# Attention and fp4 FFN, one core: projections of q and k in every second slot, v in slots 5, 9, 13 and 17 through bank 6, FFN tiles from slots 3 and 19

## The chip, the cores and the metric

One Trainium2 chip; the kernel runs on one of its cores, in one launch. The time is the device time in microseconds (us). Before the change three runs gave 3791.27 us as the median (3786.3 to 3795.46). Durations in this document come from one profiled execution, whose own time was 3785.51 us. Engines: PE is TensorE (PEld its weight loads), DVE is VectorE, ACT is ScalarE, POOL is GpSimd, SP is the engine that issues the DMAs here (SPq is its queue).

## What is computed

Eight sequences of 1024 tokens with 256 channels go through one transformer layer. In f32:

```
x = x + attn(layernorm(x))        # 16 heads of 64, causal softmax, rope on q and k
x = x + ffn(layernorm(x))         # 256 -> 704 -> 256

attn: proj = x @ W_in.T + b_in; q, k = rope(q), rope(k)
      att = softmax(mask(q k^T / 8)); y = att v; return y @ W_out.T + b_out
ffn:  fp4_linear(a, w) = quant(a) @ quant(w).T   # blocks of 16: scale = max|a| / 6, E2M1 grid
      h = silu(fp4_linear(x, w_gate)) * fp4_linear(x, w_up); return fp4_linear(h, w_down)
```

Every weight and most activations are held as two parts (high and low) of the fast f32 form of TensorE, and each product is three matmuls (helper `three`, lines 651 to 653).

## The kernel before, in words

**Steps and slots.** The work is cut into 32 steps: 8 sequences (b) times 4 groups (g) of four heads. A step has 32 score units (`unit`: head pair p, query block i of 128 rows, head e of the pair), and unit u is worked on from slot u. A step covers slots 0 to 36; slots 32 to 36 run together with slots 0 to 4 of the next step, so one step takes 32 slots of time. In this document a slot 33 of a step is called slot 1 of the next. The score width grows with i: 128 keys for u%16 = 0 or 1, up to 1024 for u%16 = 14 or 15. Steps 0 to 3 (b = 0) have no FFN and prepare its weights instead ("weights steps"); the others also carry two FFN tiles of 128 tokens of the sequence before (streams 0 and 1). The last step of each sequence (g = 3, `s.last`) also normalises the next sequence and transposes it (ln pieces). Eight FFN tiles of the last sequence are left for a tail on four streams.

**Order of work.** The order on every engine is written out by hand: `steps` runs over the slots and in each calls the engine's parts in a fixed order, and every engine executes its own instructions in that order. In a slot:

- PE: `scores` (q k^T of unit u, lines 740 to 743), `pv` (probabilities times v, every fourth slot from 7, line 773), `transposes` of the probabilities of unit u-2 (line 756), `ffn` (transposes xt and ht, gate and up matmuls gu, down matmul dn), `fill` (projection pieces qk and v, ln pieces), `proj` (output projection).
- DVE: `maximum` of unit u (1083), `inverse` of u-1 (1091), `qkv` (rope products of the qk piece of the slot before, 1049), `y_part` (1099), `ffn` (1139, 1146, 1151, 1155), `proj` (residual add, 1062), `ffn_chains` (layernorm and quantisation of an FFN tile, 1004 to 1014 and 1110 to 1120), `ln`.
- ACT: `y_part`, `exp` (902), `ffn` (936, 937, 942), `pt_copies` (925), `fill` (v copy 878, rope 867).
- POOL: `rope` (1251 adds, 1256 subtracts for the low part), `normalise` (1265), `ffn` (1277, 1279).
- SP: its DMAs and waits stand in the order of `one` in the sync block; `place` issues 24 DMAs that put roped q and k into the operand tiles.

**Chain of a unit.** Scores of u, then maximum, exp, inverse (one slot later on DVE), normalise, transposes at slot u+2, copy to SBUF, product with v. Scores of u need exp of u-2, because two score buffers alternate (PSUM banks 0 and 1, 2 and 3). Two banks (4, 5) alternate for the transposes. Bank 6 (`filler`) serves pv, the output projection and the ln pieces; bank 7 serves the FFN.

**Places of the pieces before.** qk pieces (6 matmuls of 512 columns) of p=1 in slots 0 to 3 and of p=0 in slots 16 to 19, into banks 1 and 3, which the score buffers use as well. v pieces (12 matmuls of 256 columns) in slots 5, 6, 7, 8, into banks 1, 3, 1, 7. FFN streams start at slots 6 and 20 with offsets `XT_SLOT` 3, `GU_SLOT` 4, 6, 7, 9, `HT_SLOT` 14, 15, `DN_SLOT` 16; the quantisation of x (nine operations, "qx") runs at offsets 0 to 2, that of the hidden tile ("qh") at 10 to 13. Output projections in slots 25, 29, 1 and 4.

**Waits that matter.** `scores` of u = 8 wait for the ACT copy of v piece 2 (bank 1); `fw` and the first xt wait for v piece 3 (bank 7). The first FFN load of a sequence is issued by SP at the end of the last step, after three stores of `mid`. The tail is a loop of two rounds on the engines (`Fori(0, 2)`).

## Time and profile before

| what | value |
|---|---|
| median of 3 runs | 3791.27 us (3786.3 to 3795.46) |
| profiled execution, its own time | 3785.51 us |
| its span, first to last instruction | 3783.7 us |
| PE, PEld busy | 84%, 69% |
| DVE, ACT, POOL busy | 68%, 51%, 46% |
| mean granted clock of TensorE | 0.94 |

The span is cut by the kernel's own structure: about 75 us of preparation, 4 weights steps of 96 us, 28 steps with FFN of 110 to 118 us, and a tail of about 150 us. A busy share is a mean over these. What paces a slot is read in the timeline of that slot: the bracket behind an instruction gives how long its engine was idle before it and what released it. An idle engine costs time only if the work it then does is what the next slot waits for.

### The profile page before, as it was taken

The page shows a single profiled execution, that of the slowest core. Times are in us where ns is not written, and L with a number is a line of the kernel's source. Part 1 is how long each engine was busy: PE and PEld are TensorE (multiplying, and loading weights), DVE is VectorE, ACT ScalarE, POOL GpSimd, SP SyncE. Part 2 cuts the span into 40 slices and gives each one's busy share as a digit, 9 for nine tenths or more (in the row PEclk, how much of TensorE's full clock was granted, in tenths as well). Part 3 has the DMA queues.
Part 4 walks back from the last instruction along what each step waited for, and adds up shares of the span by engine and source line. Part 5 has one row for each costly group of instructions (what it writes and reads, how often), then busy time and mean ns, then how long its engine had stood idle before and what let it go on. Part 6 is the DMA issues. An engine that isn't in the chain of part 4 may idle for free.

```text
span 3783.7 us, 76003 instructions
## 1 busy us (share of the span) xinstructions
PE 3193.0 (84%) x21879; PEld 2598.9 (69%) x21879; DVE 2579.9 (68%) x5148; ACT 1931.0 (51%) x4758; POOL 1755.5 (46%) x1952
## 2 busy tenths in 40 slices
PE   4888888888888888988898888898888888888865
PEld 3666677776777677776677767777677776777654
DVE  4556666776666767677666776767676776666767
ACT  3555555554555455555455555555555555555431
POOL 4444444454445444445444445444444444444531
PEclk8999899999999999999999999999999999999987
DMA  7333332233332333233332333233333233333320
GB/s 238 91 94 105 104 99 76 79 104 95 81 92 78 94 107 79 79 86 92 103 95 78 83 92 101 74 93 91 93 94 82 75 109 91 84 81 87 89 71 17
DMA packets 226651, 345.74 MB, mean 91 GB/s; under 512 B 56720, under 2 KB 101776, under 8 KB 226320
## 3 DMA queue, kind: packets, MB, share of 16 engines
q1 hardware_dynamic: 226320, 342.07, 33.0%
q8 instruction: 117, 1.92, 0.2%
q14 instruction: 214, 1.75, 0.2%
HBM read 112.21 MB, written 25.17 MB: 36 GB/s over the span
## 4 chain that ended last, share of the span: by engine, by line
PE 47%; DVE 27%; issue 12%; POOL 4%; ACT 4%; SPq 3%; DMA 1%; DVEq 1%; ACTq 1%; POOLq 0%
PE ps L756 9%; PE ps L773 8%; PE ps L651 7%; PE ps L653 7%; PE ps L652 7%; DVE nmax L1083 7%; DVE rot L1049 4%; PE ps L740 4%; PE ps L741 4%; POOL arena L1265 2%; DVE fstats L1004 2%; ACT arena L925 2%; DVE h L1014 2%; DVE qtmp L1120 1%; DVE qtmp L1012 1%
## 5 line engine op out<-in xcount | busy, mean ns | idle before, releaser
L1265 POOL TENSOR_SCALAR arena<-arena,rinv 128x128 f32<-128x128 f32 (+7 forms) x1029 | 782.9, 761 | 1759.2 <-DVE rinv L1091 1757.9
L902 ACT ACTIVATE arena<-ps,nmax 128x128 f32<-128x128 f32 (+7 forms) x1029 | 764.6, 743 | 1402.1 <-DVE nmax L1083 1396.7
L1083 DVE TENSOR_REDUCE nmax<-ps 128x1 f32<-128x128 f32 (+7 forms) x1029 | 770.0, 748 | 480.8 <-PE ps L743 473.7
L756 PE MATMUL ps<-identf,arena 128*128 128x128 f32 x4612 | 747.1, 288 | 251.8 <-POOL arena L1265 140.2
L925 ACT COPY arena<-ps 128x512 f32<-128x512 f32 (+3 forms) x1539 | 693.0, 485 | 123.4 <-PE ps L773 92.4
L756 PEld LDWEIGHTS ps<-identf,arena 128*128 128x128 f32 x4612 | 508.7, 144 | 355.0 <-issue 165.7
L740 PE MATMUL ps<-kh,qs 128*128 128x384 f32 (+5 forms) x1541 | 569.6, 371 | 105.5 <-ACT v L878 70.1
L773 PE MATMUL ps<-arena,v 128*64 128x256 f32 (+1 forms) x5120 | 559.1, 365 | 0.0
L741 PE MATMUL ps<-kl,qs 128*128 128x384 f32 (+5 forms) x1541 | 540.5, 352 | 0.0
L773 PEld LDWEIGHTS ps<-arena,v 128*64 128x64 f32 x5120 | 346.8, 137 | 167.4 <-issue 3.0
L1251 POOL TENSOR_TENSOR rot<-rot 128x512 f32<-128x512 f32 x263 | 358.1, 1362 | 91.3 <-DVE rot L1049 91.3
L740 PEld LDWEIGHTS ps<-kh,qs 128*128 128x128 f32 x1541 | 303.4, 197 | 129.9 <-ACT v L878 72.7
L1256 POOL TENSOR_TENSOR rot<-rot 128x512 fp32r<-128x512 f32 x260 | 340.7, 1311 | 0.5
L741 PEld LDWEIGHTS ps<-kl,qs 128*128 128x128 f32 x1541 | 304.2, 197 | 17.3
L743 PE MATMUL ps<-mask_t,identb 128*128 128x128 bf16 x1029 | 242.7, 236 | 0.0
L651 PE MATMUL ps<-xT,w_in 128*128 128x512 f32 x528 | 231.7, 439 | 2.6 <-DMA w_in<-win_split 1.3
L743 PEld LDWEIGHTS ps<-mask_t,identb 128*128 128x128 bf16 x1029 | 101.6, 99 | 167.6 <-issue 151.0
L653 PE MATMUL ps<-xT,w_in 128*128 128x512 f32 x528 | 209.1, 396 | 0.0
L652 PE MATMUL ps<-xT,w_in 128*128 128x512 f32 x528 | 208.6, 395 | 0.0
L1049 DVE SCALAR_TENSOR_TENSOR rot<-ps,bqk_t,sin_t 128x512 f32<-128x512 f32 x264 | 194.7, 737 | 16.3 <-DMA kl<-rot 11.8
L902 ACT ACTIVATION_READ_ACCUMULATOR arena<-ps,nmax 128x1 f32 x1029 | 200.3, 195 | 0.0
L1062 DVE TENSOR_TENSOR resid<-ps,resid 128x512 f32<-128x512 f32 x128 | 88.5, 692 | 162.4 <-PE ps L653 162.4
(222 smaller groups left out, 6225.1 us busy)
## 6 DMA issues: line engine op xcount, KB each, us to landing
qs<-rot SPq DMA_DIRECT2D x1040, 64.0 KB, 2.0
kh<-rot SPq DMA_DIRECT2D x1040, 64.0 KB, 2.0
kl<-rot SPq DMA_DIRECT2D x1040, 64.0 KB, 2.0
w_in<-win_split SPq DMA_DIRECT2D x65, 512.0 KB, 3.7
w_v<-wv_split SPq DMA_DIRECT2D x33, 512.0 KB, 3.3
w_out<-wout_split SPq DMA_DIRECT2D x33, 512.0 KB, 3.8
resid<-in_x SPq DMA_DIRECT2D x9, 1024.0 KB, 5.4
mid<-resid SPq DMA_DIRECT2D x32, 256.0 KB, 2.3
```

The lines of the kernel that those rows point to most:

```text
L651: pe.matmul(dst, lhs(0), rhs(0), start=first, stop=False)
L652: pe.matmul(dst, lhs(0), rhs(1), start=False, stop=False)
L653: return pe.matmul(dst, lhs(1), rhs(0), start=False, stop=last)
L740: pe.matmul(dst, lhs, kh[:, hh, keys], start=True, stop=False)
L741: mm = pe.matmul(dst, lhs, kl[:, hh, keys], start=False, stop=not last)
L756: mm = pe.transpose(ps[:, 4 + tg % 2, j * P:(j + 1) * P], prob(u, (j0 + j) * P, P), identf[:, :])
L773: mm = pe.matmul(ps[HD * e:HD * (e + 1), 6, q0:QB], v[:, j, (2 * p + e) * HD:(2 * p + e + 1) * HD], pt(PT_SLOT[c] + j, e)[:, q0:QB], start ...
L902: act.activation(prob(u, 0, w).rearrange("p (c k) -> p c k", k=chunk), src, ACT.Exp, bias=nmax[:, u % STATS:u % STATS + 1], scale=1.0, acc ...
L925: act.copy(pt_dst(u, j0, nj), ps[:, 4 + tg % 2, 0:nj * P].rearrange("p (j q) -> p j q", q=P)).then_inc(pt_ok, 1)
L1083: dve.tensor_reduce(nmax[:, u % STATS:u % STATS + 1], ps[:, b0:b0 + w // chunk, 0:chunk], axis=AX.XY, op=ALU.max, negate=True).then_inc(ma ...
L1251: pool.tensor_tensor(r[:, 2 * ab], r[:, 2 * ab], r[:, 2 * ab + 1], (ALU.add, ALU.subtract)[ab]).then_inc(rope_add, 1)
L1265: pool.tensor_scalar(pr, pr, rinv[:, u % STATS:u % STATS + 1], 1.0, ALU.mult, ALU.mult).then_inc(prob_ok, 1)
```

## The change

q and k pieces go to offsets 0, 2, 4, 6 of each half step, the v pieces to slots 5, 9, 13, 17 through bank 6, and the FFN tiles start at slots 3 and 19 with other offsets. The waits on bank 6 become one wait on the user before, from a table. Streams' first slots of the tail that the last step has already run are skipped, and the tail's loop is written out. In the last step of a sequence SP loads the first two ln chunks earlier, before `place(…, 1, 0)`, and stores chunk 0 of `mid` before `place(…, 0, 1)`.

```diff
-XT_SLOT, GU_SLOT, HT_SLOT, DN_SLOT = 3, (4, 6, 7, 9), (14, 15), 16
-FFN0 = (6, 20)
+XT_SLOT, GU_SLOT, HT_SLOT, DN_SLOT = 3, (4, 6, 8, 10), (15, 16), 17
+FFN0 = (3, 19)
-for _kind, _at in (("ln", (-1, -1, -1, 0)), ("qx", (0, 0, 0, 1, 1, 1, 2, 2, 2)), ("qh", (10, 10, 10, 10, 11, 11, 12, 12, 13))):
+for _kind, _at in (("ln", (-1, -1, -1, 0)), ("qx", (0, 0, 0, 1, 1, 1, 2, 2, 2)), ("qh", (11, 11, 11, 12, 12, 12, 13, 13, 13))):
-V_SLOT = (5, 6, 7, 8)
-ROPE_ADD, ROPE_LO = ((2, 3), (4, 5)), ((5, 6), (7, 8))
-ROPE_HI = ((3, 4), (5, 6))
+QK_AT = (0, 2, 4, 6)
+V_SLOT = (5, 9, 13, 17)
+ROPE_ADD, ROPE_LO = ((3, 4), (7, 8)), ((5, 6), (9, 10))
+ROPE_HI = ((4, 5), (8, 9))
-def v_bank(k):
-    return (1, 3, 1, 7)[k]
-LN_STAT, LN_NORM = (7, 9, 11, 13), (8, 10, 12, 14)
-LN_SLOT = (8, 12, 13, 16)
+LN_STAT, LN_NORM = (7, 9, 13, 15), (8, 10, 14, 16)
+LN_SLOT = (10, 12, 17, 18)
+BANK6 = {}
+for _last in (False, True):
+    _users = [(PV_SLOT + 4 * k, 0, "pv", k) for k in range(NBLOCK)]
+    _users += [(at, 1, "v", k) for k, at in enumerate(V_SLOT)]
+    _users += [(at, 2, "ln", k) for k, at in enumerate(LN_SLOT) if _last]
+    _users += [(at, 3, "proj", k) for k, at in enumerate(PROJ_SLOT)]
+    _users.sort()
+    for _before, _user in zip([(0, 0, None, 0)] + _users, _users):
+        BANK6[(_last, *_user[2:])] = _before[2:]
+        def begun(k, j, at):
+            return (k, j) == (0, 0) and at + FFN0[0] <= SLOTS - UNITS
+        def bank6_free(eng, s, kind, k):      # in place of the count of users before the slot
+            before, at = BANK6[(s.last, kind, k)]
+            if before == "pv":
+                eng.wait_ge(y_lo, NBLOCK * s.n + at + 1)
+            elif before == "v":
+                eng.wait_ge(v_ok, 4 * s.n + at + 1)
+            elif before == "ln":
+                eng.wait_ge(ln_lo, LN_CHUNKS * (s.b + 1) + at + 1)
+            elif before == "proj":
+                eng.wait_ge(proj_add, 4 * (s.n + 1) + at + 1)
+            else:
+                eng.wait_ge(proj_add, 4 * (s.n + 1))
 sync:
                 if s.last:
+                    sp.wait_ge(rope_mul, 4 * s.qkv(1) + 2)
+                    settle(sp)
+                    for k in range(2):
+                        ln_load((s.b + 1) % B, k)
+                place(s.qkv(1), 1, 0)
+                if s.last:
                     sp.wait_ge(rope_mul, 4 * s.qkv(1) + 4)
                     settle(sp)
-                    for k in range(LN_CHUNKS):
+                    for k in range(2, LN_CHUNKS):
                         ln_load((s.b + 1) % B, k)
-                place(s.qkv(1), 1, 0)
...
+                if s.last:
+                    mid_store(s, 0)
                 place(s.qkv(0), 0, 1)
                 if s.last:
-                    for c in range(3):
+                    for c in (1, 2):
                         mid_store(s, c)
 tensor:
             def v_piece(s, k):
-                bank = ps[:, v_bank(k), :]
+                bank = filler
...
-                if k < 2:
-                    pe.wait_ge(rope_mul, 4 * s.qkv(1) + k + 3)
-                elif k == 2:
-                    pe.wait_ge(v_ok, 4 * s.n + 1)
+                bank6_free(pe, s, "v", k)
-                    if 0 <= slot - QKV0[p] < 4:
-                        qk_piece(s.qkv(p), slot - QKV0[p], s.row(p))
+                    if slot - QKV0[p] in QK_AT:
+                        qk_piece(s.qkv(p), QK_AT.index(slot - QKV0[p]), s.row(p))
             def scores:
-                if u == 8:
-                    pe.wait_ge(v_ok, 4 * s.n + 3)
+                if u in (8, 9):
+                    pe.wait_ge(rope_mul, 4 * s.qkv(1) + u - 5)
             def fw, def ffn:
-                            pe.wait_ge(v_ok, 4 * s.n + 4)
-                    if slot == FFN0[0] + XT_SLOT:
-                        pe.wait_ge(v_ok, 4 * s.n + 4)
 tail, on PE, ACT, DVE and POOL alike:
-            with pe.Fori(0, 2) as j:
+            for j in range(2):
                 for slot in range(-1, TAIL_SLOTS):
                     for k, stream in enumerate(tail):
-                        ffn_piece(stream, tail_count(k, j), slot - FFN0_TAIL[k])
+                        if not begun(k, j, slot - FFN0_TAIL[k]):
+                            ffn_piece(stream, tail_count(k, j), slot - FFN0_TAIL[k])
```

The ACT copy of a v piece reads `filler` as well, DVE's `qkv` follows `QK_AT` one slot behind, and SP's weight loads and `place` calls keep their order.

## Rows read from the trace of the kernel before

**Rows 1.** The page's first part: busy us (share of the span) and instructions.
```profile
PE 3193.0 (84%) x21879; PEld 2598.9 (69%) x21879; DVE 2579.9 (68%) x5148; ACT 1931.0 (51%) x4758; POOL 1755.5 (46%) x1952
```
**Rows 2.** Windows: start:end, us, busy per engine (instructions), PE's granted clock, DMA share, GB/s.
```profile
563.78:673.99 110.21, 96.24 (x679) 78.47 (x678) 75.36 (x149) 58.94 (x147) 51.79 (x58) 0.97 0.31 82
784.22:902.04 117.82, 101.57 (x695) 82.97 (x694) 87.10 (x181) 61.14 (x151) 59.59 (x66) 0.94 0.34 93
85.00:181.00 96.00, 81.43 (x574) 63.62 (x573) 55.19 (x110) 53.81 (x132) 45.33 (x48) 0.96 0.34 92
3640.00:3783.00 143.00, 73.67 (x400) 65.26 (x400) 103.39 (x221) 23.11 (x56) 28.97 (x40) 0.71 0.08 25
```
**Rows 3.** Windows inside the step from 563.78: slot 7, slots 20 and 21, slot 22.
```profile
589.90:596.00 6.10, 3.43 (x29) 2.58 (x27) 4.42 (x9) 3.13 (x8) 4.22 (x6) 1.00 0.24 70
633.60:638.90 5.30, 2.47 (x17) 1.56 (x16) 5.16 (x12) 2.22 (x6) 2.78 (x4) 1.00 0.00 2
638.90:646.20 7.30, 5.60 (x27) 4.98 (x27) 5.15 (x12) 2.73 (x8) 4.16 (x6) 0.53 0.00 0
```
**Rows 4.** Timeline, slots 30 to 8: start us, us, engine, instruction, [idle before <-releaser].
```profile
552.06 0.88 PE L756 MATMUL ps<-identf,arena 128*128 128x128 f32 x6 [0.50 <-ACT arena L925]
554.34 0.88 PE L756 MATMUL ps<-identf,arena 128*128 128x128 f32 x6 [0.53 <-ACT arena L925]
561.66 0.89 DVE L1007 TENSOR_TENSOR h<-h,fstats 128x704 f32<-128x704 f32 x1
562.47 1.22 DVE L1083 TENSOR_REDUCE nmax<-ps 128x1 f32<-128x1024 f32 x1
565.45 1.09 PE L756 MATMUL ps<-identf,arena 128*128 128x128 f32 x8 [1.19 <-ACT arena L925]
595.99 0.41 PE L740 MATMUL ps<-kh,qs 128*128 128x320 f32 x1 [2.67 <-ACT v L878]
600.91 0.33 PE L785 MATMUL ps<-identf,qtmp 128*128 128x128 f32 x1 [1.02 <-DVE qtmp L1014]
```
**Rows 5.** Timeline, slot 2 of the step after the last: the ht transposes.
```profile
3624.86 0.65 PE L808 MATMUL ps<-identf,h 128*128 128x128 f32 x4 [1.16 <-DVE h L1014]
```
**Rows 6.** Groups of instructions, kept apart by shape: busy us, mean ns | idle before.
```profile
L1049 DVE SCALAR_TENSOR_TENSOR rot<-ps,bqk_t,sin_t 128x512 f32<-128x512 f32 x264 | 194.7, 737 | 16.3 <-DMA kl<-rot 11.8
L1083 DVE TENSOR_REDUCE nmax<-ps 128x1 f32<-128x640 f32 x128 | 105.0, 820 | 44.3 <-PE ps L743 43.5
L1265 POOL TENSOR_SCALAR arena<-arena,rinv 128x512 f32<-128x512 f32 x128 | 94.5, 738 | 160.4 <-DVE rinv L1091 160.4
L1251 POOL TENSOR_TENSOR rot<-rot 128x512 f32<-128x512 f32 x263 | 358.1, 1362 | 91.3 <-DVE rot L1049 91.3
L1008 DVE TENSOR_SCALAR qtmp<-qtmp 128x256 int32<-128x256 int32 x58 | 54.4, 939 | 2.0
L1013 DVE TENSOR_TENSOR qtmp<-qtmp 128x256 f32<-128x256 f32 x58 | 48.5, 836 | 2.0
```
**Rows 7.** One line's durations, min/median/max ns: an operation of the quantisation of x.
```profile
L1013 DVE TENSOR_TENSOR qtmp<-qtmp x58: 424/611/1405, 488.8 to 3719.7; 128x256 f32<-128x256 f32 x58
L1008 DVE TENSOR_SCALAR qtmp<-qtmp x58: 293/673/1257, 484.1 to 3716.6; 128x256 int32<-128x256 int32 x58
```
**Rows 8.** Timeline of slot 19: an operation of DVE and one of POOL at the same time.
```profile
629.31 1.84 POOL L1251 TENSOR_TENSOR rot<-rot 128x512 f32<-128x512 f32 x1 [0.85 <-DVE rot L1049]
630.06 1.84 DVE L1013 TENSOR_TENSOR h<-h,qtmp 128x704 f32<-128x704 f32 x1
```
**Rows 9.** Timeline of SP and PE, slot 2 after a sequence's last step.
```profile
909.98 0.28 PE L740 MATMUL ps<-kh,qs 128*128 128x256 f32 x1
912.52 1.79 SPq L525 DMA_DIRECT2D mid<-resid  x3
914.85 0.38 SPq L513 DMA_DIRECT2D xf<-mid  x1
```
**Rows 10.** The page's last part, DMA issues: count, KB each, median us to landing.
```profile
xf<-mid SPq DMA_DIRECT2D x60, 128.0 KB, 2.0
```

36 lines of the change are left out of this document (15 added, 21 removed).

## The prediction, on record before the run

> **What bounds the kernel now.** I read the page's first part first: PE is busy 84% of the span, DVE 68%, and no other engine is near [rows 1]. Then I cut the span by the kernel's own steps. An ordinary step with FFN takes 110.21 us, of which PE is busy 96.24, so it is idle 14.0; the last step of a sequence takes 117.82; a weights step 96.00 with 81.43 busy; the tail is DVE's, 103.4 busy of 143 [rows 2]. There are 21 steps of the ordinary kind, 7 last ones and 4 weights steps. PE sets the pace of the steps, and what an edit can win is PE's idle time and the time in which it runs at a lower clock. Both stand in a few slots of the timeline:
>
> - Slot 8: the scores of u = 8 wait 2.67 us for the ACT copy of v piece 2 [rows 4]. That is all of the idle time of slot 7's window, 6.10 us with PE busy 3.43 [rows 3].
> - Slot 9: xt waits 1.02 for the quantisation of x [rows 4].
> - Slots 0 and 2: the transposes wait 1.19 for an ACT copy [rows 4], ht waits 1.16 for the quantisation of h [rows 5].
> - Slots 20 to 22: idle 2.83 and then 1.70 us while DVE is busy 5.16 of 5.30 and 5.15 of 7.30 [rows 3]. Here DVE sets the pace: it has four rope pairs (slots 17 to 20), the quantisation of h (16 to 19) and of x (20 to 22) on top of the maxima.
> - Slots 28 and 29: 0.50 and 0.53 behind ACT copies [rows 4].
>
> After the idle of slots 20 and 21 the granted clock falls from 1.00 to 0.53, so to the 1.2 GHz level, and the 27 matmuls of the next window are busy 5.60 us [rows 3]; at 2.4 GHz that is 5.60 x 0.53 = 3.0, so the fall costs about 2.5 us a step. So an ordinary step is 93.7 us of PE work at full clock, 14.0 of idle time and 2.5 of low clock.
>
> **Ordinary step, part by part.** No matmul and no vector operation is added or removed; each is moved. I replay the step in two halves, each instruction with the duration of its row or of its neighbour, and list the idle time of PE that comes out.
>
> First half, slots 30 to 13 (slot 30 begins in the same state as before, since gate-up piece 4 and a projection stand in slot 29 in both):
> - Slot 0: of the quantisation of h, three operations now stand in slot 30 and not four; the 0.89 us of L1007, which stood in front of the maximum of u = 31 [rows 4], come behind it. Exp and the ACT copies start about 0.8 earlier: idle 1.19 becomes about 0.45.
> - Slot 2: the quantisation of h is over in slot 0 and not in slot 1, ht waits for nothing: 1.16 becomes 0.
> - Slot 4: dn waits for the second ht part: about 0.3 (0.1 before).
> - Slots 5 and 6: DVE stops in slot 4 for the projection of PE (its residual add stands before the chain), then does three operations of x, the maximum, a rope pair (2 x 0.74 [rows 6]) and the last three operations. The result is xt waiting about 2.0 us in slot 6, and the transposes 0.4 before it. This is the stall that takes the place of slot 9's.
> - Slot 8: the v wait, 2.67, goes: scores of 8 and 9 now wait for rope products of slots 5 and 7, done before. What is late next is slot 9's transposes: slot 8 has no filler, and from the end of its scores the chain maximum 0.82, inverse, normalise 0.74 [rows 6] with some 0.6 of inverse and handovers takes about 2.2, while PE has about 1.35 of work (transposes of unit 6, scores of unit 9): idle 0.85.
> - Slots 12 and 13 have the pattern that slots 28 and 29 have now (gate-up piece 3, nothing, gate-up piece 4 plus 12 matmuls): 1.04 [rows 4], where 11 to 14 lose 0.7 now.
>
> Sum 5.1, against 7.2 now.
>
> Second half, slots 14 to 29: the same without a projection in slots 17 and 20: 0.45, 0.3, the transposes of slot 22 1.05 (slot 21 has no filler), xt 2.0, slot 25 0.85, slots 28 and 29 1.04: 5.7, against 6.8 now. Most of that is gained because the ropes of slots 18 and 20 go to 19, 21 and 23.
>
> Full clock and these waits give 93.7 + 10.8 = 104.5 us.
>
> To this comes the lower clock. It has fallen after idle stretches of 2.8 us in 5.3. In the new order PE does about 1.1 us of work in 4.1 before xt of slot 22, and about 1.4 in 4 before xt of slot 6. Behind both, slots 6, 7 and 22, 23 hold 4.5 us of PE work each that paces the slot (a qk piece, scores, pv, gate), which at half rate costs up to 4, less the 0.85 of idle time in slots 9 and 25 that absorbs it: 3 us a fall. I take one fall a step: 107.5, rounded up to 107.7 for the handovers that I left out. Bounds: no fall 104.7, two falls 110.7. So -2.5 us a step, from -5.5 to +0.5, times 28 steps: -70, from -154 to +14.
>
> The Trainium skill, TensorE: Matmul & The Clock Gate, Part 1, has the same thing as a rule: the throttled clock is the default and activity releases it. By that rule both idle stretches, in slots 6 and 22, would bring the slow clock. The trace agrees where PE idled longest, with 0.53 in the window behind slots 20 and 21 [rows 3], and leaves slot 7 at 1.00 after 2.67 idle [rows 3]. The step by the rule is the upper bound above, rival 1 below.
>
> **DVE against POOL.** The same x operations take from 0.42 to 1.41 us (L1013) and 0.29 to 1.26 (L1008) [rows 7], 0.84 and 0.94 on average [rows 6]; the long ones lie beside a rope operation of POOL, of which both then take 1.84 [rows 8]. Before, x of stream 0 lay beside the low parts of the rope (slots 6 to 8); now, in slots 3 to 5, it lies beside two adds and one low part. I count this as unchanged, 0, with 1.4 us a step as the upper end (one more rope operation of 1.36 [rows 6] in the way of xt) and -1.4 as the lower one.
>
> The Trainium skill, SBUF — State Buffer, Who interferes with whom, says that the shared port pair of Vector and GpSimd is an exclusive lock that is held for a whole instruction. Rows 8 agree. By that rule one collision costs up to 1.36, which is the end I already gave.
>
> **Last steps.** They take 7.6 us more than an ordinary one now [rows 2], of which PE's own ln work is some 3. The ln pieces move from 8, 12, 13, 16 into 10, 12, 17, 18, and the first data is loaded behind the rope product of slot 3 and not of slot 4, while v no longer stands beside them. I take -2 a step, -14 in all (0 to -35).
>
> **The first FFN load of a sequence.** SP issues it after the whole of `place(0, 0, 1)` and the stores of `mid`. Now that is at 914.85, 4.9 us after slot 2 began at 909.98 [rows 9], and it lands 2.0 later [rows 10]: 916.9. Stream 0 needed it in slot 5. Now it needs it at the end of slot 2, near 913.9 on that clock. One store less stands in front, -0.6, and slots are shorter while SP's DMAs aren't, so 3 us of DVE waiting; dn of slot 4, which hangs on DVE, is late by as much. Eight times: +24 (0 to +45).
>
> **Weights steps.** 14.6 us idle a step [rows 2], spread like the above but without FFN. The v wait goes, the light slots 9, 13, 18, 20 get filler: -1.5 each, -6 (+4 to -20).
>
> **Tail and rest.** The layernorm and six operations of one stream of eight go from the DVE-bound tail into slots where DVE has room: -3 (0 to -5). Writing the loop out: 0, it runs once; a few us of instruction loading are possible either way. The SP waits: `place(1, 1)` and the weight loads come two slots or more later, and what needs them (slots 24, 5) is further off than the 15 us that a place takes; 0. New waits on bank 6: v of slot 5 waits for the residual add of slot 4, which is over about when PE gets there; up to 0.3 a step, within the bounds above. Behind it on PE stand the scores of slot 6, which would be late by the same.
>
> **Sum.** -70 - 14 + 24 - 6 - 3 = -69 us on the profiled execution's 3785.5 (1.8 us of it around the span, unchanged). The median of the runs lies 5.8 above that execution, so 3791.3 - 69 = 3722 us.
>
> **The rivals.**
> 1. *The clock falls in both halves* (slower). Place: the idle in front of xt in slots 6 and 22. Price: 28 x (+0.5) + 24 - 14 - 6 - 3 = +15, so 3806. For it: the same length of idle brings the fall now, and the window of slot 7, 2.67 us idle, is as long as the one that I expect in slot 6. Against: that window and the one after it stood at 1.00. It decides from where idle and clock add 5.5 us to a step at full clock.
> 2. *No fall at all.* xt is a little earlier, PE never rests that long: 28 x (-5.5) + 1 = -153, so 3638. Against: my replay takes the short durations of DVE's x operations, and rows 7 have long ones.
> 3. *The gain is used up*: DVE is bound in slots 3 to 6 and 19 to 22 by contention with POOL (+1.4) and by the load (+45): -70 + 39 + 45 - 14 - 6 - 3 = -9, so 3782, no change that can be told.
> 4. *The FFN load costs nothing*, since DVE's wait ends under pv of slot 3: 3722 - 24 = 3698, inside the forecast's own range.
>
> **Chances.** A measurement can tell 0.2%, 7.6 us, from no change. Forecast, with rival 4 inside it, own range 3680 to 3765: 0.56. Rival 2, 3600 to 3680: 0.13. Rival 3, 3765 to 3799: 0.12, half of it inside 0.2%. Rival 1, 3799 and more: 0.19. Faster 0.75, same 0.06, slower 0.19. The range for 8 in 10 is 3655 to 3805.
>
> **What would show each step.** Right: no wait of L740 for ACT; no wait of ht (L808) for DVE's L1014; xt (L785) waiting 1.5 to 2.5 us in slots 6 and 22; L756 waiting in slots 9, 13, 25, 29 about 0.5 to 0.9 each; an ordinary step of 106.5 to 109 us; one stretch at half clock in a step, behind slot 22; DVE's L1110 waiting for the DMA of xf some 3 us, eight times. Wrong: a step at or above 110; two stretches at half clock; the v pieces waiting for bank 6; the last steps still 7 us longer than the others.

## The result, and the profile after

The changed kernel takes 3759.4 us (median of 4 runs, 3751.6 to 3767.5), the kernel before 3788.8 on the same chip (4 runs, 3785.3 to 3795.5). The ratio is 0.9921, 95% interval 0.9893 to 0.9948: 29 us faster, where 69 were forecast. The direction was right and the forecast's own range (3680 to 3765) held the time; the size was less than half. The profiled execution took 3767.5 us, 18 less than that of before, so its sums below explain 18 of the 29.

The first part of the page after: busy us (share of the span) and instructions of each engine.
```profile
PE 3138.7 (83%) x21873; PEld 2564.2 (68%) x21873; DVE 2501.9 (66%) x5144; ACT 1932.2 (51%) x4757; POOL 1757.2 (47%) x1951
```
PE is busy 54 us less than in [rows 1] with the same matmuls, and its mean granted clock rose from 0.94 to 0.956: that is time at the lower clock that went. DVE is busy 78 us less with the same operations. All of it is the quantisation of x, 312.6 us in all before and 234.6 after; that of h grew from 457.7 to 476.6 (sums over the timeline). One operation of each shows it, with count, busy us and mean ns: h before, x after (before, it is in [rows 6]), h after.
```profile
L1008 DVE TENSOR_SCALAR qtmp<-h 128x704 int32<-128x704 int32 x60 | 31.2, 520 | 0.0
L1022 DVE TENSOR_SCALAR qtmp<-qtmp 128x256 int32<-128x256 int32 x58 | 17.1, 294 | 2.0
L1022 DVE TENSOR_SCALAR qtmp<-h 128x704 int32<-128x704 int32 x60 | 79.1, 1318 | 2.0
```
The same x operation fell from 939 to 294 ns, and the one of h rose from 520 to 1318: the overlap with POOL went from x to h (this one of h ran beside POOL in 32 of 60 cases before and in all 60 after). In all, DVE works 77 us less beside POOL (1195 before, 1119 after).

Windows of whole steps after, as in [rows 2]: an ordinary step, the last step of the same sequence, the first of the next, a stretch of the weights steps about as long as one of them, the tail. Start:end, us, busy per engine (instructions), PE's granted clock, DMA share, GB/s.
```profile
665.48:771.17 105.69, 93.48 (x679) 76.39 (x678) 72.23 (x149) 58.96 (x147) 51.53 (x59) 1.00 0.32 85
771.17:893.37 122.20, 100.11 (x696) 82.46 (x694) 84.48 (x181) 61.61 (x151) 60.45 (x67) 0.96 0.34 93
893.37:1003.79 110.42, 95.04 (x679) 77.70 (x678) 73.23 (x149) 58.78 (x147) 51.58 (x59) 0.98 0.36 99
86.00:180.00 94.00, 81.18 (x578) 64.97 (x577) 58.97 (x113) 54.73 (x135) 46.18 (x48) 0.97 0.36 94
3616.00:3765.00 149.00, 75.15 (x415) 67.74 (x413) 103.82 (x223) 23.81 (x59) 31.55 (x41) 0.73 0.09 27
```
The ordinary step went from 110.21 to 105.69 us; the last step went the other way, from 117.82 to 122.20.

To find the place I cut each step in two, at the first score of unit 0 and of unit 16, and averaged each half by kind over the profiled execution. This table is worked out from the timeline; A is slots 0 to 15, B slots 16 to 31.

| half (count) | before | after | difference in all |
|---|---|---|---|
| ordinary A (14) | 57.49 | 54.69 | -39.3 |
| ordinary B (14) | 52.87 | 51.59 | -18.0 |
| first of a sequence, A (6 + 1 without a jump) | 60.56, 56.59 | 63.04, 53.32 | +11.6 |
| the same, B (6 + 1) | 52.84, 52.88 | 52.31, 54.01 | -2.0 |
| last of a sequence, A (7) | 63.36 | 60.65 | -18.9 |
| last of a sequence, B (7) | 54.63 | 61.97 | +51.4 |
| weights steps (7 halves) | | | -1.6 |

The sum is -16.8; the tail adds 0.7 and the start, with the first half step, takes 1.9 off. One line holds most of the miss: the second half of a last step, 7.3 us longer and not shorter.

Slots 16 to 19 after, of an ordinary and of the last step:
```profile
719.80:732.95 13.15, 11.90 (x95) 9.78 (x94) 10.79 (x22) 6.95 (x20) 4.48 (x7) 1.00 0.33 90
831.12:853.62 22.50, 14.46 (x104) 12.37 (x102) 16.06 (x34) 8.72 (x22) 8.88 (x9) 0.92 0.29 80
```
PE is busy 2.6 us longer there, part of it at the lower clock, and the slots take 9.35 more. Slots 16 to 19 of the same step before:
```profile
847.40:861.53 14.13, 13.11 (x93) 10.34 (x91) 13.57 (x25) 6.47 (x20) 7.16 (x9) 1.00 0.39 117
```
That was 1.6 more than the 12.49 of an ordinary step before.

What stands in them after, from the timeline of slots 16 and 17: start us, us, engine, instruction, [idle before <-releaser].
```profile
833.28 1.09 PE L771 MATMUL ps<-identf,arena 128*128 128x128 f32 x8 [1.67 <-POOL arena L1281]
834.01 0.75 DVE L1036 BATCH_NORM_STATS2 st<-sin_t 128x6 f32<-128x256 f32 x2
837.20 1.69 DVE L1027 TENSOR_TENSOR h<-h,qtmp 128x704 f32<-128x704 f32 x1
838.12 1.91 POOL L1340 TENSOR_TENSOR resid<-resid,arena 128x512 f32<-128x512 f32 x1
838.28 1.09 PE L771 MATMUL ps<-identf,arena 128*128 128x128 f32 x8 [2.28 <-POOL arena L1281]
838.92 1.86 DVE L1028 TENSOR_TENSOR h<-h,fstats 128x704 f32<-128x704 f32 x1
840.71 0.72 DVE L1049 TENSOR_SCALAR sin_t<-sin_t,mv,rstd 128x256 f32<-128x256 f32 x2
842.96 0.61 ACT L891 COPY v<-ps 128x512 f32<-128x512 f32 x1
843.70 1.11 PE L677 MATMUL ps<-identf,cos_t 128*128 128x128 f32 x4 [2.90 <-ACT v L891]
```
DVE has the norm's statistics (L1036), the quantisation of h (L1027, L1028) and the norm (L1049) in one stretch, and POOL's bias add (L1340) beside h; the two h operations and the add take 1.7 to 1.9 us, the collision of [rows 8]. Then the norm's transposes (L677) wait 2.90 us for v's copy, since both use bank 6 in slot 17. In the kernel before the two kinds of DVE work stood apart, the norm of the last chunk ending in slot 14 and the quantisation of h beginning in slot 16:
```profile
843.52 1.42 DVE L1035 TENSOR_SCALAR sin_t<-sin_t,mv,rstd 128x256 f32<-128x256 f32 x2
848.97 0.88 DVE L1004 TENSOR_REDUCE fstats<-h 128x44 f32<-128x704 f32 x1
```
The waits of the changed kernel, whole run: waiting line <- releaser: us, times, longest.
```profile
PE ps L771 <- POOL arena L1281: 158.8, 138, 4.5
PE ps L800 <- DVE qtmp L1028: 124.2, 58, 14.5
PE ps L788 <- DVE xT L1054: 31.3, 16, 5.2
DVE fstats L1124 <- DMA xf<-mid: 28.8, 8, 4.9
PE ps L669 <- DVE hqT L1165: 28.7, 58, 3.5
PE ps L677 <- ACT v L891: 18.7, 8, 2.9
```
xt (L800) waits 2.14 us on average (1.92 without the one wait of 14.5), forecast about 2.0; the FFN load (L1124) 3.6 us, eight times, forecast 3. The rows for L788 and L677 are bank 6: 50 us of waiting that the sum did not hold. All of it stands in last steps, where a norm piece now stands one slot ahead of a pv piece (slots 10 and 11, 18 and 19) and another behind a v piece (slot 17). I come back to them with the first experiments.

### The profile page after: what moved, and what is told of

The parts are those of the page before. It is cut to its first block, busy times and chain, and to the rows that moved or that the text cites. A ratio compares the mean times of both kernels' runs of the same rounds, so it can differ in the third digit from the quotient of the medians.

```text
span 3765.6 us, 75847 instructions
## 1 busy us (share of the span) xinstructions
PE 3138.7 (83%) x21873; PEld 2564.2 (68%) x21873; DVE 2501.9 (66%) x5144; ACT 1932.2 (51%) x4757; POOL 1757.2 (47%) x1951
## 3 DMA queue, kind: packets, MB, share of 16 engines
q14 instruction: 215, 1.76, 0.2%
## 4 chain that ended last, share of the span: by engine, by line
PE 51%; DVE 20%; issue 11%; SPq 7%; ACT 6%; DMA 2%; POOL 2%; DVEq 1%; ACTq 0%; POOLq 0%
PE ps L788 12%; PE ps L669 8%; PE ps L671 7%; PE ps L670 7%; PE ps L771 7%; PE ps L755 4%; PE ps L756 4%; DVE nmax L1097 3%; ACT arena L938 3%; DVE rot L1063 2%; SPq L521 2%; SPq L522 2%; SPq L520 2%; DVE h L1026 2%; DVE h L1027 2%
## 5 line engine op out<-in xcount | busy, mean ns | idle before, releaser
L1281 POOL TENSOR_SCALAR arena<-arena,rinv 128x128 f32<-128x128 f32 (+7 forms) x1029 | 806.1, 783 | 1768.2 <-DVE rinv L1105 1767.5
L771 PE MATMUL ps<-identf,arena 128*128 128x128 f32 x4612 | 731.4, 284 | 310.6 <-POOL arena L1281 158.8
L771 PEld LDWEIGHTS ps<-identf,arena 128*128 128x128 f32 x4612 | 498.1, 142 | 421.1 <-ACT arena L938 202.6
L788 PE MATMUL ps<-arena,v 128*64 128x256 f32 (+1 forms) x5120 | 562.7, 366 | 42.8 <-DVE xT L1054 31.3
L756 PE MATMUL ps<-kl,qs 128*128 128x384 f32 (+5 forms) x1541 | 529.7, 345 | 0.0
L788 PEld LDWEIGHTS ps<-arena,v 128*64 128x64 f32 x5120 | 353.8, 138 | 207.5 <-issue 49.2
L1267 POOL TENSOR_TENSOR rot<-rot 128x512 f32<-128x512 f32 x262 | 338.4, 1292 | 51.3 <-DVE rot L1063 51.3
L669 PE MATMUL ps<-xT,w_in 128*128 128x512 f32 x526 | 236.5, 450 | 1.6 <-DMA w_in<-win_split 1.3
L670 PE MATMUL ps<-xT,w_in 128*128 128x512 f32 x526 | 217.2, 413 | 0.0
L671 PE MATMUL ps<-xT,w_in 128*128 128x512 f32 x526 | 217.1, 413 | 0.0
L1063 DVE SCALAR_TENSOR_TENSOR rot<-ps,bqk_t,sin_t 128x512 f32<-128x512 f32 x262 | 192.9, 736 | 9.4 <-DMA kl<-rot 9.1
L1063 DVE SCALAR_TENSOR_TENSOR rot<-ps,bqk_t,cos_t 128x512 f32<-128x512 f32 x262 | 192.9, 737 | 0.8
```

Source lines behind the costliest of these rows:

```text
L669: pe.matmul(dst, lhs(0), rhs(0), start=first, stop=False)
L670: pe.matmul(dst, lhs(0), rhs(1), start=False, stop=False)
L671: return pe.matmul(dst, lhs(1), rhs(0), start=False, stop=last)
L756: mm = pe.matmul(dst, lhs, kl[:, hh, keys], start=False, stop=not last)
L771: mm = pe.transpose(ps[:, 4 + tg % 2, j * P:(j + 1) * P], prob(u, (j0 + j) * P, P), identf[:, :])
L788: mm = pe.matmul(ps[HD * e:HD * (e + 1), 6, q0:QB], v[:, j, (2 * p + e) * HD:(2 * p + e + 1) * HD], pt(PT_SLOT[c] + j, e)[:, q0:QB], start ...
```

## The experiments

All ratios are to the kernel before, measured on the same chip. "Three edits" stands for the norm piece in slot 16, the early statistics and the early FFN load together.

**1. One norm piece out of slot 17.**
```diff
-LN_SLOT = (10, 12, 17, 18)
+LN_SLOT = (10, 12, 16, 18)
```


> The third FFN-norm piece of a sequence's last step goes from slot 17 to slot 16, so that slot 17 holds one user of bank 6 (the v piece) instead of two. In the changed kernel the second half of a last step takes 61.97 us, against 51.40 for the usual second half of an ordinary step. Bank theory: two users of bank 6 in one slot cost the ln wait of 2.90 us for ScalarE's copy of v and the pv wait of 1.18 us in slot 19; both go or shrink, and the second half of a last step falls by 3 to 4 us, to about 58.5, which is 25 to 30 us over the run (8 last steps), to about 3732. Rival, VectorE theory: the norm's arithmetic beside the quantisation of h in slots 13 to 16 makes the scores' transposes late, and the bank only shows the delay; then the half changes by less than 1 us and the time by less than 8 us, or it gets worse by 1 to 2 us a step, because the norm piece now needs its input one slot sooner.

3765.3 us, ratio 0.9932 (0.9912 to 0.9951): no change against the changed kernel. The last B halves fell by 0.8 (61.20). The bank is a small part by itself: the 2.90 us that the norm piece waited for v's copy are gone, and the v piece of slot 17 now waits 2.70 for DVE (L1054).

**2. Statistics and norms earlier.**
```diff
-LN_STAT, LN_NORM = (7, 9, 13, 15), (8, 10, 14, 16)
+LN_STAT, LN_NORM = (7, 9, 12, 13), (8, 10, 13, 14)
```


> The statistics of the third and fourth norm chunks of a last step go from slots 13 and 15 to 12 and 13, their norms from 14 and 16 to 13 and 14; the order on bank 6 stays. VectorE theory: these instructions stand beside the qh pieces of slots 14 to 16, and the transposes of slots 16 and 17 wait 1.67 and 2.28 us for the engines of the softmax, where the ordinary step has 0.79 and 0; moved ahead of qh they stall nothing, and the second half of a last step falls by about 3 us (61.97 to 59), the run by 20 to 25 us. Bank theory: the waits in slots 17 and 19 stay (2.90 and 1.18 us) and the half changes by less than 1 us. Either way slots 12 and 13 may get up to 1 us slower, as two more instructions stand there.

3759.4, ratio 0.9930 (0.9905 to 0.9954). The last B halves fell by 2.0 (59.96), two thirds of what the VectorE theory wanted; but the waits of slots 17 and 19 stayed (3.16 and 1.18 us), as the bank theory wanted, so neither holds alone. The median did not move. The profiled execution took 3750.3, 17 less than that of the changed kernel and the fastest of its four, which reach up to 3768.9: a gain of 14 us, which is what the last B halves give, cannot be told from nothing by these times. The first halves of first steps, which still wait for the load, spread most (57.8 to 67.4 in six of them, with one or two clock falls).

**3. The FFN load ahead of the placing of q and k.** In SP's program, behind the store of the first chunk:
```diff
                 if s.last:
                     mid_store(s, 0)
+                    sp.wait_ge(mid_out[0], 16 * (s.b + 1))
+                    settle(sp)
+                    ffn_load(s.b, 0, 0)
                 place(s.qkv(0), 0, 1)
                 if s.last:
                     for c in (1, 2):
                         mid_store(s, c)
-                    sp.wait_ge(mid_out[0], 16 * (s.b + 1))
-                    settle(sp)
-                    ffn_load(s.b, 0, 0)
```


> The first FFN load of the next sequence is issued by the DMA queue right behind the store of the first chunk in the tail of a last step, ahead of the placing of q, k and v of the next sequence, and no longer behind it. Theory: the first step of a sequence waits 3.6 us (8 times, 28.8 us in all) on VectorE for this load, and its first half is 63.04 us against 54.69 in ordinary steps; with the load early the wait goes to 0 and what follows it (transposes in slot 4, 1.48 us) shrinks, so the first half falls by 4 to 6 us and the run by 30 to 45 us. Rival: the placing of q, k, v is what the first step waits for next; put behind the load it comes late by the load's issue and its wait for the store (about 2 to 4 us), the first scores of the next sequence wait instead, and the run changes by less than 10 us, or gets slower.

3741.9, ratio 0.9875 (0.9856 to 0.9895): 17 us less than the changed kernel. The row of L1124 is gone from the waits. First A halves fell from 63.04 to 60.34 and the one without a jump by 3.15. The theory holds for the wait and missed the size: 2.7 a step and not 4 to 6, as the other half of these steps' extra time is not the load (experiments 6 and 9).

**4. The three edits together.**

> The three edits together: third norm piece in slot 16, statistics and norms of the last two chunks in slots 12 to 14, first FFN load ahead of the placing. If the bank, VectorE and load costs are separate, the gains add: 25 + 20 + 35 = 80 us, to about 3680. If the bank and VectorE costs are two views of one delay, the gain of the first two together is that of the larger alone, and this kernel stands at 3759 less 30 less 35, about 3695 to 3700. If none of them was the cause, it stays above 3745.

3725.5, ratio 0.9835 (0.9816 to 0.9854). The last B halves are 58.36, 3.6 below the changed kernel, against 0.8 and 2.0 apart: in these halves the gains add, and a little more. The load's part stays as in experiment 3. The time is none of the three that were forecast (3680, 3695 to 3700, above 3745): the two theories were right in direction, and each gain was put too high.

**5. The parts of the change: q, k and v new, FFN tiles in their old slots.**
```diff
-XT_SLOT, GU_SLOT, HT_SLOT, DN_SLOT = 3, (4, 6, 8, 10), (15, 16), 17
-FFN0 = (3, 19)
+XT_SLOT, GU_SLOT, HT_SLOT, DN_SLOT = 3, (4, 6, 7, 9), (14, 15), 16
+FFN0 = (6, 20)
```
and the quantisation of h in its old places.

> The projections and v stand as in the changed kernel, the FFN tiles as before the change (streams from slots 6 and 20, their old offsets, the old places of the qh pieces). It parts the change in two. If the new places of q, k and v carry the gain, this kernel is at 3740 to 3765, and its last steps show whether the loss in their second half (54.63 before, 61.97 after) comes from v and ln in slot 17 (then it stays above 59) or from qh in slots 14 to 16 (now 16 and 17 by the old places: then it is below 57). If the FFN's places carry it, this kernel is within 10 us of the one before, 3786. The first step of a sequence then has no wait for the FFN load (28.8 us, 8 times, after the change), since stream 0 begins three slots later: first halves below 60.

3788.1, ratio 1.0003 (0.9993 to 1.0013). The new places of q, k and v are worth nothing by themselves; the gain comes when the FFN's are added. What the FFN's new places are worth with q, k and v in their old ones was not run. An ordinary step of this kernel, as a window:
```profile
1119.59:1229.09 109.50, 97.88 (x679) 80.60 (x678) 71.95 (x149) 59.05 (x147) 51.85 (x58) 0.94 0.31 82
```
Its A halves are 59.58, 2.1 longer than before, with a stretch of some 10 us at half clock from slot 8 or 9 on, where the quantisation of x and the ropes now meet (transposes wait 2.08 and 1.76 us, xt 0.96). Its B halves are 50.00, 2.9 shorter. The 2.67 us wait for v that the prediction counted as won [rows 4] was won, and spent in the next slots. The last B halves are 57.03, on the edge of the two cases that were forecast (above 59, below 57), and 7.0 over its ordinary ones, against 1.8 before and 10.4 after the change: by this count 5.2 us of a last step's loss come with the q/k/v and norm places and 3.4 with the FFN's. The first halves of first steps are 61.77 on average and not below 60: the wait for the load is gone, and their ordinary halves are longer by themselves.

**6. The q/k piece ahead of xt in slots 6 and 22**, on the kernel with three edits:
```diff
-            steps(pe, (scores, pv, transposes, ffn, fill, proj))
+            steps(pe, (scores, pv, transposes, fill_early, ffn, fill_late, proj))
```
where `fill_early` is `fill` in slots 6 and 22 and `fill_late` in all others.

> The kernel with the three edits (3725.5), and in slots 6 and 22 the q/k piece now stands ahead of the transposes of the quantised x (xt) on TensorE. In those slots PE waits 1.82 us each for DVE's L1028, 2.14 on average over 58. Theory: the piece has its input and its bank, it fills the wait, and a step gets shorter by 1.4 to 1.8 in each half: 58 x 1.4 = 80 us less at most, about 3650; and the clock, which fell in 1 of 5 steps behind these slots, falls less often. Rival: DVE, not PE, paces slots 4 to 7 (it is busy 4.14 of 5.25 us in slot 6), and xt going later puts hqT, the first gate products and the rope late instead: less than 0.5 us a slot, 3700 to 3725, or a slower kernel if the gate products of slot 7 wait for hqT.

3641.3, ratio 0.9614 (0.9598 to 0.9630): 84 us less than without the swap, by exchanging two pieces in TensorE's program. Ordinary halves went from 54.70 and 51.41 to 53.43 and 50.48, and no ordinary half has a clock fall. The forecast of 1.4 to 1.8 a half was too high (1.1 on average); the rest of the 84 us comes from first and last steps (first and last halves: 3.4 and 0.8 in A, 2.9 and 1.8 in B) and from falls that went.

**7. Three operations of x one slot earlier**, on the kernel with three edits:
```diff
-("qx", (0, 0, 0, 1, 1, 1, 2, 2, 2))
+("qx", (0, 0, 0, 0, 0, 0, 2, 2, 2))
```


> The kernel with the three edits (3725.5), and the three middle operations of the quantisation of x (L1021, L1022, L1024) one slot earlier, ahead of the residual add, where VectorE idles 2.4 us. Two effects are expected. First steps: the outer loop's jump lies behind slot 4, VectorE does these three (1.0 us) between the add and the jump, then idles 3.8 to 4.3 us after it, 1.5 to 3 us longer than TensorE, and the transposes of slot 6 wait 3.3. If the jump's length is fixed, DVE is back 1.0 us sooner and that wait is 2.3: first halves from 60.67 to 59.7. Rival: the engines leave the jump together with something else (a transfer of instructions), and the half stays at 60.6. Ordinary steps: the row maximum of slot 5, the rope and L1026 to L1028 all come 1.0 us sooner, so the wait of xt in slots 6 and 22 falls from 1.82 to 0.8: 2 us a step, 58 x 0.9 = 50 us. Together 3665 to 3680; if only DVE's count of operations matters and not their order, 3720 to 3730.

3673.6, ratio 0.9699 (0.9683 to 0.9715), inside the forecast (3665 to 3680), but not by its steps. Ordinary A halves: -1.7. Ordinary B halves: +1.4, since 13 of 14 now have a clock fall. First A halves: -4.6 and not -1.0.

The clock, from windows. From the start of slot 21 to xt in slot 22, and what follows, in this kernel:
```profile
1166.92:1171.42 4.50, 1.89 (x12) 1.08 (x10) 3.81 (x8) 2.05 (x6) 2.91 (x3) 1.00 0.00 2
1171.42:1175.00 3.58, 3.58 (x10) 2.61 (x10) 1.04 (x3) 1.42 (x4) 1.84 (x2) 0.54 0.00 0
```
The same place in the changed kernel:
```profile
737.81:742.43 4.62, 1.90 (x12) 1.09 (x10) 4.48 (x11) 1.46 (x4) 1.82 (x2) 1.00 0.00 0
742.43:745.00 2.57, 2.57 (x15) 1.90 (x17) 1.21 (x4) 1.42 (x4) 1.78 (x2) 1.00 0.00 0
```
The same 1.9 us of PE work, more idle time (2.72 against 2.61 us), and 15 matmuls at full clock behind it instead of 10 at 0.54. So the length of an idle stretch alone does not say whether the clock falls, and the prediction's rule for it was too simple. What does decide it, these runs leave open.

**8. Swap and earlier x together.**

> The swap in slots 6 and 22 and the earlier quantisation of x together. Apart they stand at 3641 and 3674. With the swap xt waits 0.45 us for DVE, and T of slots 6 and 22 0.52 and 0.91; with the quantisation 1.0 us earlier both waits in the first half go: 53.43 to 52.7. In the second half DVE waits for nothing in slot 20 but the scores, so it gains 0.4: 50.48 to 50.0. The clock: the earlier quantisation alone brought a fall in 13 of 14 second halves (52.80 instead of 51.40), behind 0.79 + 1.82 us of idle time in slot 22. If idle time in front of xt is what brings it, the fall is gone here, since only 0.8 to 0.9 us of it are left. First halves of first steps lose the wait after the jump: 57.30 to 55. Sum: 3641 less 28 x 1.2 less 7 x 2, about 3595 (3580 to 3615). If the clock falls here too, about 3640.

3600.1, ratio 0.9497 (0.9482 to 0.9513), forecast 3595. Ordinary steps are 52.01 and 50.33 us and none of their 28 halves has a fall, which agrees with its forecast, that the fall would go once the swap had taken most of the idle time in front of xt away.

**9. The stall behind the loop's jump.** Once per sequence the outer loop jumps back, between slots 4 and 5. In the kernel with three edits, timeline of that place:
```profile
1350.22 0.38 SPq L508 DMA_DIRECT2D w_out<-wout_split  x1
1350.35 0.44 PE L755 MATMUL ps<-kh,qs 128*128 128x384 f32 x1 [1.26 <-issue]
1350.52 0.29 DVE L1024 TENSOR_SCALAR qtmp<-qtmp 128x256 f32<-128x256 f32 x1
1355.01 0.56 DVE L1097 TENSOR_REDUCE nmax<-ps 128x1 f32<-128x384 f32 x1 [4.20 <-issue]
1356.52 0.54 PE L771 MATMUL ps<-identf,arena 128*128 128x128 f32 x3 [3.30 <-POOL arena L1281]
```
and its windows from the jump on:
```profile
1350.80:1354.00 3.20, 2.43 (x19) 2.01 (x18) 0.01 (x1) 0.00 (x0) 0.00 (x0) 1.00 0.86 279
1354.00:1355.00 1.00, 0.00 (x0) 0.00 (x0) 0.00 (x0) 0.00 (x0) 0.00 (x0) 1.00 0.08 28
1356.50:1362.50 6.00, 4.05 (x13) 3.12 (x13) 3.47 (x7) 2.56 (x7) 3.08 (x3) 0.59 0.56 178
```
DVE stands for 4.20 us ("issue": nothing that the profile shows), while the DMA engines carry the weights; PE, which jumped earlier, stood only 1.26, but then waits 3.30 for the softmax of DVE's maximum, and its clock falls to 0.59. Over the six jumps PE's stall of this kind is 1.0 to 1.6 us here and DVE's 3.8 to 4.3. In experiment 7 DVE's last operation ahead of the jump ended at 1338.5, the weights were issued at 1339.89, and DVE was back 2.80 later, released by the scores and not by "issue":
```profile
1337.81 0.69 DVE L1076 TENSOR_TENSOR resid<-ps,resid 128x512 f32<-128x512 f32 x1 [1.75 <-PE ps L671]
1341.30 0.56 DVE L1097 TENSOR_REDUCE nmax<-ps 128x1 f32<-128x384 f32 x1 [2.80 <-PE ps L758]
```
The test takes the weights load away from there:
```diff
                 w_in_load(0, (s.g + 1) % G)
+                w_out_load(s.g)
...
-                w_out_load((s.g + 1) % G)
...
-                        pe.wait_ge(w_out_ok, 16 * (s.n + 1))
+                        pe.wait_ge(w_out_ok, 16 * (s.n + 2))
```


> The kernel with the three edits (3725.5), and the load of the output projection's weights (512 KB) is issued at the next step's w_in load, some two slots later, and no longer behind the projection's last product. It tests what makes VectorE's stall after the outer loop's jump longer than TensorE's: there DVE jumps at 1350.8, while that load takes 0.88 to 0.91 of the DMA engines up to 1354, and works again at 1355.0; where it jumped at 1338.5, ahead of the load, it was back in 2.8 us. Theory: instructions come by the same DMA engines and queue behind the weights; with the load later DVE's stall of 3.8 to 4.3 falls to 2.6 or less and the first half of a sequence's first step from 60.67 to 58 or 58.5, 7 x 2.4 = 17 us, to about 3708; ordinary steps stay. Rival: the length of the stall is a matter of DVE's own code, then the half stays at 60.6 and the run at 3725.

3707.1, ratio 0.9780 (0.9764 to 0.9796), where 3708 was forecast, but again only partly for that reason. DVE's stall falls from 4.1 to 3.2 on average (2.9 to 3.5) and not to 2.6, and in four of six it now ends with PE's scores and not with "issue"; the first A halves fall by 1.5, to 59.17, mostly because the half-clock stretch behind is shorter in four of six. These halves are 9 us of the 25 between the two profiled executions; as much comes from first B halves, which have fewer clock falls. That DVE's stall holds a transfer that competes with the weights is supported; that this is all of its extra length is not. The page counts 215 and 113 packets on two queues of the kind "instruction", which says that instructions do come by DMA.

**10. A slot of its own for the fourth v piece**, with early load and statistics:
```diff
-V_SLOT = (5, 9, 13, 17)
+V_SLOT = (5, 9, 13, 16)
```


> Load ahead of the placing and statistics early, as in the kernel with three edits, but the third norm piece stays in slot 17 and the fourth v piece goes from 17 to 16, so that slots 15 to 19 hold one user of bank 6 each (pv, v, ln, ln, pv) and v no longer waits for the norm's transposed copy. With three edits the v piece of slot 17 waits 2.52 us for DVE's L1054 and pv of slot 19 waits 1.18; the second half of a last step is 58.36. Bank theory: with a slot of its own for each the 2.5 us go, and the half is 56 to 57; the run 3725 - 8 x 2 = 3710. Rival, DVE load (it is busy 5.65 of 5.73 us in slot 16 and 5.34 of 5.43 in 17): the wait turns up elsewhere and the half stays at 58 or above. Ordinary steps change by less than 0.5 us: slot 16 gets 1.5 us of TensorE work more, slot 17 that much less.

3718.0, ratio 0.9818 (0.9801 to 0.9834). The last B halves are 59.09, not below 58: a bank without a neighbour gives 0.9 against experiment 2 and nothing against experiment 4. The rival holds: the wait turns up elsewhere. The run is some 7 us below experiment 4, whose ordinary and first halves have more clock falls; the ordinary halves here have none.

**11. The bias adds of slots 10, 12, 14 and 16 moved to 12, 14, 28 and 30**, on the kernel of experiment 8:
```diff
-BIAS_SLOT = (10, 12, 14, 16)
+BIAS_SLOT = (12, 14, 28, 30)
```


> The kernel with both, and GpSimd's four bias adds of a last step (L1340, 1.29 us each, 1.91 in slot 16) in slots 12, 14, 28 and 30, where GpSimd has 0 to 0.5 us of work, instead of 10, 12, 14 and 16. In slot 16 the last one stands beside VectorE's h operations, which take 1.73 and 1.85 us there, and it ends at 1.91. Theory: part of a last step's extra time is that collision; without it slot 16 is 1 to 1.5 us shorter, the wait of slot 9 (2.95 for POOL) unchanged, and the second half of a last step falls by 1 to 1.5, 8 times: 8 to 12 us less than the kernel with both. Rival: VectorE is full with the norm and qh in any case, and the adds in slots 28 and 30 cost what the others save: within 4 us.

3595.9, ratio 0.9483 (0.9467 to 0.9499). The last B halves fell from 56.43 to 55.69, so half of the collision theory's gain; the two intervals overlap and the 4 us by themselves are not told from nothing.

**12. The norm ahead of the quantisation in VectorE's program**, on the kernel of experiment 11:
```diff
-            steps(dve, (maximum, inverse, qkv, y_part, ffn, proj, ffn_chains, ln))
+            steps(dve, (maximum, inverse, qkv, y_part, ffn, proj, ln, ffn_chains))
```


> The kernel with both edits and the bias adds moved (3595.9), and in VectorE's program the norm's operations of a slot stand ahead of the FFN's quantisation chains and no longer behind them. In slot 16 of a last step the copy L1063 out of bank 6 starts at 1246.71, behind L1035, L1036 and L1037, and slot 16 lasts 7.25 us against 3.60 in an ordinary step. Queue-order theory: the copy goes ahead, the norm and v leave bank 6 sooner, and the half falls by 1 to 2 us, 55.7 to 54.3: 8 x 1.4 = 11 us less. Load theory: VectorE is busy 7.11 of those 7.25 us and only the order of the same work changes; then the half stays within 0.7 us, or grows, as qh and then ht in slot 18 come late because VectorE idles for TensorE's transposes with qh behind it. Ordinary steps hold no norm and stay at 52.0 and 50.3.

3619.3, ratio 0.9547 (0.9531 to 0.9563): 23 us slower. The last B halves are 59.29, 3.6 longer, with a new wait of 1.82 in slot 18 and a second clock fall. The order is not the trouble; DVE now stands 3.40 us in front of the copy of a norm piece (L1063) with the quantisation of h behind it, as the load theory expected. It is that theory that stands.

**13. Experiments 9 and 11 together.**

> The kernel with both edits and the bias adds moved (3595.9), and the load of the output projection's weights at the next step's w_in load. Alone on the kernel with three edits it shortened VectorE's stall after the jump from 4.2 to 3.4 us and the first half of a first step by 1.5. Here VectorE jumps ahead of that load already and waits for TensorE (2.8 us, PE's own stall 2.4 to 2.9), so if the load is what the instructions queue behind, nothing is left of it for VectorE, but TensorE's stall may shorten from 2.6 to the 1.3 that it had where DVE jumped later: 0 to 7 us less. If TensorE's stall does not depend on it: no change, 3592 to 3600.

3594.2, ratio 0.9484 (0.9468 to 0.9500). No change: where DVE jumps early, the weights do not matter, and PE's own stall stays at 2.6 to 2.7 on average.

Experiments 8, 11 and 13 are all faster than both the kernel before and the changed one, by 5% and 4%: 3594 to 3600 us. Their ordinary step, from the kernel of experiment 8:
```profile
972.30:1074.62 102.32, 93.52 (x679) 76.18 (x677) 71.61 (x149) 58.83 (x147) 51.34 (x59) 1.00 0.34 89
```
The 93.5 us of PE work are those of the prediction (93.7), and the idle time went from 14.0 before to 8.8.

## Why the prediction was wrong, step by step

Forecast and measurement by kind of step, in the profiled executions:

| term | forecast | measured |
|---|---|---|
| 14 ordinary steps | -35 | -57.3 |
| 7 first steps (ordinary gain and load) | +3.5 | +9.6 |
| 7 last steps (ordinary gain and -2) | -31.5 | +32.5 |
| weights steps | -6 | -1.6 |
| tail (with the eighth load), start | 0 | -1.2 |
| sum | -69 | -18 |

**Last steps: the term that failed, 64 us too low where the whole miss is 51.** (The ordinary steps came out 22 us better than forecast; that the range still held the time is owed to them, and so in part luck.) The prediction said "while v no longer stands beside them. I take -2 a step". It looked at what left the norm's slots and not at what came: the quantisation of h moved two slots earlier, from 16 to 19 into 14 to 16, and the norms of the last chunks two slots later, into 14 and 16, and both are DVE's. In ordinary steps DVE is already busy 4.5 of 4.65 us in slot 15 and 3.5 of 3.6 in slot 16. Experiment 2 moves the norm's arithmetic one or two slots ahead and wins 2.0 us, experiment 4 wins 3.6 with the piece in slot 16 as well; experiments 10 and 12 show that neither a free bank nor another order helps. The sign is settled, and that DVE's load in these slots is a cause. That it is the whole cause is not shown. A last step took 1.8 us more than an ordinary one in its second half before and 10.4 after; 5.4 remain in the kernel of experiment 11. There slot 16 lasts 7.14 us against 3.61, with DVE busy 7.04 of them, and slot 19 5.43 against 4.09, of which pv waits 1.18. One last step is a weights step, without an FFN tile: no quantisation of h stands beside its norms. Its second half still went from 48.04 to 51.29 us, while that of the weights step before it went from 45.99 to 46.42. So 2.8 us, of the 8.6 that the last steps with FFN lost against ordinary ones, come without norm and h meeting. Experiment 5 fits that: it has 5.2 us of the loss, though in it norm and h meet in slot 16 only. The prediction had named "the last steps still 7 us longer than the others" as a sign of being wrong; they are 16 us longer.

**Bank 6.** "Up to 0.3 a step" was looked at for v in slot 5 alone. That wait is there, 0.1 to 0.2. In last steps the same bank passes from v to the norm to pv within slots 17 to 19, and there it showed 2.90 and 1.18 us. The 2.90 is, by experiments 1 and 10, mostly the delay of DVE seen at another place. The 1.18 is not, and in the first half the bank passes from the norm to pv as well:
```profile
814.35 1.74 PE L788 MATMUL ps<-arena,v 128*64 128x256 f32 x16 [2.25 <-DVE xT L1054]
849.92 2.38 PE L788 MATMUL ps<-arena,v 128*64 128x256 f32 x20 [1.18 <-DVE xT L1054]
```
Two of the four norm pieces now stand in slots 10 and 18, one slot ahead of pv in 11 and 19, and pv waits until ACT and DVE (L1054) have copied them out of the bank. Before, with the pieces in 8, 12, 13 and 16, there was no such wait. Now every last step with an FFN has 2.25 us in slot 11 and 1.18 in slot 19 (2.04 in one of them). So have all the variants here within about 0.1 us, but for experiment 10, with 2.43 in slot 19. The last weights step has 5.19 in slot 11 and 1.23 in slot 19. Together they are the 31 us of L788's row, and the last steps lost 32.5. What these waits cost is not shown, since a wait can take the place of another, and no experiment moved these two norm pieces: this rival to the account by DVE's load stands untested.

**Ordinary step.** The replay without a fall gave 104.5 us and the steps take 105.7. Right: no scores waiting for v, no ht wait behind L1028 in slot 2; xt 1.82 in slots 6 and 22, or 2.14 on the average over all (1.5 to 2.5 forecast); 0.83 in slots 9 and 25 (0.5 to 0.9); 1.04 in slots 12 and 13 (1.04). Too low: slot 0 keeps 0.79 (0.45), slot 2 has 0.53 behind an ACT copy (0). In all PE idles 12.2 us of this step and not 10.8 (the terms of the first half add up to 5.0, where 5.1 was written), and its work is 93.5 (93.7). The forecast of 107.7 was wrong by its clock term: "I take one fall a step". Of 28 ordinary halves, 4 had one, at 1.6 us in the first half and 2.6 in the second (forecast 3). The whole step averaged 106.28, just under the band of 106.5 to 109. Rival 2, no fall at all, was nearer for these steps, rival 1 was wrong. Against rival 1 the prediction held that the clock stood at 1.00 behind the 2.67 us wait of slot 8. That was read in one step; in 10 of the 14 ordinary steps before there is a stretch of 3.2 to 3.5 us at half clock in slots 8 and 9. This is slot 8 of the step that follows the one in [rows 3]:
```profile
706.12:709.63 3.51, 3.51 (x21) 3.41 (x22) 3.16 (x6) 1.68 (x4) 1.98 (x3) 0.71 0.40 98
```
The halves with it and without it are equally long (57.2 to 57.9 us), so it cost nothing that shows, and the argument was weaker than it looked.

The Trainium skill, TensorE: Matmul & The Clock Gate, Part 1, was read in the prediction as saying that both idle stretches would bring the slow clock, as activity is what releases it. By that reading the ordinary step would be 110.7; it is 106.28, and the two pairs of windows in experiment 7 do not agree with it as applied there: equal work, and the fall where the idle time was less.

**First load.** 3.6 us of waiting, forecast 3, and experiment 3 confirms the mechanism. A first step behind a jump still came out 1.95 us longer than before, and not 0.5: behind the load wait stand the transposes of slot 4, up to 3.4 us late, one or two clock falls, and the jump.

**"Writing the loop out: 0".** The written-out loop cost nothing that shows. But the prediction kept the jump's stall as it was. PE's got shorter (2.3 to 2.8 us before, 1.0 to 2.5 after). DVE's, hidden before under PE's (it was back after 2.7 to 3.2 us, with PE's scores), came on the path: x's operations now stand in front of the jump and delay DVE's own by 1 us, into the weights transfer, and it stands 3.0 to 4.25. A first A half takes 8.35 us more than an ordinary one in the changed kernel (3.07 before); 5.65 of that remain without the load's wait (experiment 3) and 3.06 when the operations leave the jump's place as well (experiment 7).

**DVE against POOL.** Counted as 0, with -1.4 us a step as the lower end. DVE is busy 75.4 us of an ordinary step before and 72.2 after, since x's operations no longer lie beside POOL's; the replay had taken their short durations, which is why its 2.0 us for xt came out right. The collisions went to h instead, and the prediction did not look there. In last steps they appear as L1340 beside L1027 and L1028. The Trainium skill, SBUF — State Buffer, Who interferes with whom, has the shared port pair of Vector and GpSimd as an exclusive lock. The trace agrees: 1.91 and 1.86 us at once, where their medians over the run are 1.29 and 0.89; experiment 11 finds only 0.7 us a last step in it.

## What to carry to other kernels

When operations are moved, list for every slot all that arrives in it, also in the rare kinds of step, with every passing of a shared bank from one user to the next, and add up each engine's busy time there; a slot that is full in the ordinary step has no room for a rare guest. Where an engine waits for an operand, first look whether a piece that is ready can go ahead of it in that engine's own program: two pieces exchanged gave 84 us here, nearly three times the whole change. And cut a result by kind of step before explaining it: the gain of 57 us in ordinary steps and the loss of 32 in last ones were both hidden in a difference of 29 (18 between the profiled executions).
